# A decoder layer on one core: the loop over the steps, run by registers on five engines, is written out

## The chip, the cores and the metric

The kernel runs on one core of one Trainium2 chip. A core has five engines that run their own instruction streams: TensorE (PE; its weight loads are listed as PEld), VectorE (DVE), ScalarE (ACT), GpSimd (POOL) and SyncE (SP, which here only issues DMA transfers). They meet through semaphores: an instruction may wait until a semaphore has reached a value, and adds one to another when it is done. The metric is the device time of one execution, in microseconds (us).

## The reference

x is 16 sequences of 256 rows of 512 elements, float32. Three blocks follow one another, each added to x:

```
x = x + r * rmsnorm(h) @ Wo       # h: linear recurrence over the 256 rows, from
                                  # f = sigmoid(n(x) @ Wf), c = silu(n(x) @ Wc); r = silu(n(x) @ Wr)
x = x + out_w @ relu(layernorm(softmax(theta(ctx) . phi(n(x))) . g(n(x)))) + ctx
x = x + n(x) @ ternary(ffn_w) + bias
```

n is a layernorm over the 512 elements of a row. The products are done in float32 accuracy by splitting each operand into a high and a low part (`_hi`, `_lo`) and multiplying high by high, low by high and high by low.

## The kernel before

A step `i` handles two sequences. In step `i` the first block (gates, scan, product with Wo) runs for the pair `i`, while the second and third blocks run for the two sequences of the pair before, `n0 = 2i - 2` and `n1 = 2i - 1`. There are 8 pairs, so the program is `start()`, steps 1 to 7 and `tail()`. On each engine a hand-written list `step(i, more)` gives the order of its work. Steps 1 to 6 are run by a hardware loop (`Fori`), in which `i` lives in a register; step 7 is written out behind it with `i = 7` as a Python number and with `more=False`, which leaves out the work for a next pair.

Every wait is made against a count that grows with the step, as `t * KT + (e + 1)`. Inside `Fori` this is an expression of the register, and the program holds an instruction that computes it (listed as REGISTER_ALU or ISA in the order of instructions) ahead of the instruction that waits. In `start()`, step 7 and `tail()` the counts are constants. SP computes its DMA addresses in the loop in the same way.

The passage that the prediction speaks of lies at the end of a step, from the last product with Wo to the first projections of the next sequence:

- PE L1273 (`mean_sq`) gives the mean square of the recurrence's output; DVE L1931 and POOL L539 (`norm_m`, a power of -0.5) make the scale of it.
- DVE L1939 (`residual_1`, twice) adds the first block to x and sums the rows; DVE L1946 (`mean_b`) makes the mean.
- ACT L853 (twice) sums the squares of the rows; DVE L1951 (`variance_b`), POOL L539 (`norm_b`) and DVE L1957 (`shift_b`) make the two numbers of the layernorm.
- ACT L861 (`fn`) normalises the rows, ACT L872 (`fx_high`) rounds them to the high part, and PE L1279 (`g_high`, `phi_high`) multiplies them.
- On POOL the two subtractions L327 (`ctx_low`, 128x512 elements each) stand right behind the L539 of `norm_b`. They wait for ACT L881 (`ctx_high`).

After it, ACT L890 (`gt_copy`) copies the product g out of PSUM when PE L1284 is done, and PE L1340 transposes it; ACT L895 makes `ph_hi` and DVE L1977 makes `ph_lo` for PE L1370. In the third block's part of the step DVE L1926 makes the low part that PE L1261 waits for.

Of the kernel before, what the change touches and what calls it, by code (L numbers as in the profile page):

```python
# [83 lines left out]
def build(nc, x, ctx_in, wr, wf, wc, wo, ln_scale, theta_w, theta_b, phi_w, phi_b, g_w, g_b,  # L84
# [3 lines left out]
    PAIRS = B // 2  # L88
# [20 lines left out]
    with stack:  # L109
# [168 lines left out]
        for line in LAST:  # L278
            shared, total = sem("last_" + line.split()[0]), 0
            for word in line.split():  # L280
                name, _, number = word.partition("*")
                last[name], before[name] = shared, total
                total += int(number or 1)
# [127 lines left out]
        def _(sp):  # L411
# [74 lines left out]
            def start():  # L486
                load_x(0)
                load_weight(prob[:, :, :], rows(wf), w_here[F])
                load_weight(fin[:, :, :], rows(wc)[:, 2:4, :], w_here[C][1])
                load_weight(cx[:, :, :], rows(wc)[:, 0:2, :], w_here[C][0])  # L490
                load_weight(res[:, :, :], rows(wr), w_here[R])
                load_ffn()
                load_projection(0)
                load_x(1)
                load_projection(1)
                load_projection(2)
                first_ctx()
                load_out_w()
                load_wide()
                load_wo()  # L500
                first_res(0)
                first_res(1)

            def step(i, more):
                n0, n1 = i * 2 - 2, i * 2 - 1
                load_next(i, more)
                load_ctx(SA, n1)
                load_res(n0, 0)
                store(SA, n0)
                load_ctx(SA, i * 2)  # L510
                store(SA, n1)
                load_res(n1, 1)
# [3 lines left out]
                store(SB, n1)  # L516

            start()
            with sp.Fori(1, PAIRS - 1) as i:
                step(i, True)  # L520
            step(PAIRS - 1, False)
            tail(2 * PAIRS - 2, 2 * PAIRS - 1)
# [4 lines left out]
        def _(pool):  # L527
# [118 lines left out]
            def start():  # L646
                constants()
                norm_x(0)
                up0_product_c(0, 0)
                even_g(0, 0)  # L650
                up0_product_f(0, 0)
                up0_product_c(0, 1)
                up0_product_f(0, 1)
                up0_product_c(0, 2)
                norm_x(1)
                up0_product_f(0, 2)
                even_g(0, 1)
                up0_product_c(0, 3)
                up0_product_f(0, 3)
                top_up(0, 4)  # L660
                top_up(0, 5)
                top_up(0, 6)
                top_up(0, 7)
                top_down(0, 6)
                top_down(0, 5)
                top_down(0, 4)
                down_product(pool, 0, 3)
                down_join(pool, 0, 3)
                sum_sq(0, 1)
                even_g(0, 2)  # L670
                even_g(0, 3)
                sum_sq(0, 2)
                sum_sq(0, 3)
                norm_m(0)
                ctx_low(SA, 0, 1)
                ctx_low(SA, 0, 0)
                norm_b(0, 0)
                norm_b(1, 1)

            def step(i, more):  # L680
                n0, n1 = i * 2 - 2, i * 2 - 1
                ctx_plus(SA, n0, 0, 0)
                even_g(i, 0)
                ctx_plus(SA, n0, 0, 1)
                even_g(i, 1)
                up0_product_c(i, 0)
                up0_product_f(i, 0)
                up0_product_c(i, 1)
                up0_product_f(i, 1)
                even_g(i, 2)  # L690
                norm_t(SA, n0)
                if more: norm_x(i + 1)
                up0_product_c(i, 2)
                fin_sum(SA, n0, 0, 0)
                fin_sum(SA, n0, 0, 1)
                up0_product_c(i, 3)
                up0_product_f(i, 2)
                norm_c(SA, n0)
                up0_product_f(i, 3)
                ctx_low(SA, n1, 0)  # L700
                ctx_plus(SA, n1, 1, 0)
                ctx_plus(SA, n1, 1, 1)
                up_join(pool, i, 1)
                up_product_f(pool, i, 1)
                top_up(i, 4)
                top_up(i, 5)
                top_up(i, 6)
                even_g(i, 3)
                top_up(i, 7)
                norm_t(SA, n1)  # L710
                top_down(i, 6)
                top_down(i, 5)
                top_down(i, 4)
                fin_sum(SA, n1, 1, 0)
                down_product(pool, i, 3)
                down_join(pool, i, 3)
                norm_c(SA, n1)
                sum_sq(i, 1)
                sum_sq(i, 2)
                fin_sum(SA, n1, 1, 1)  # L720
                sum_sq(i, 3)
                norm_m(i)
                norm_b(i * 2, 0)
                ctx_low(SA, i * 2, 1)
                ctx_low(SA, i * 2, 0)
                norm_b(i * 2 + 1, 1)
# [14 lines left out]
                norm_c(SB, n1)  # L741

            start()
            with pool.Fori(1, PAIRS - 1) as i:
                step(i, True)
            step(PAIRS - 1, False)
            tail(2 * PAIRS - 2, 2 * PAIRS - 1)
# [3 lines left out]
        def _(act):  # L751
# [433 lines left out]
                square_c(SB, n1, 1, 1)  # L1185

            start()
            with act.Fori(1, PAIRS - 1) as i:
                step(i, True)
            step(PAIRS - 1, False)  # L1190
            tail(2 * PAIRS - 2, 2 * PAIRS - 1)
# [3 lines left out]
        def _(pe):  # L1195
# [303 lines left out]
            def start():  # L1499
                transpose_x(0, 0)  # L1500
                transpose_x(0, 1)
                transpose_x(0, 2)
                gates(0, 0, 1)
                transpose_x(0, 3)
                gates(0, 1, 7)
                mean_abs()
                gates(0, 8, 24)
                turn_projections(0)
                gates(0, 32, 10)
                turn_projections(1)  # L1510
                gates(0, 42, 2)
                turn_wq(0)
                turn_wq(1)
                gates(0, 44, 2)
                transpose_x(1, 0)
                turn_wq(2)
                transpose_x(1, 1)
                turn_wq(3)
                gates(0, 46, 2)
                transpose_x(1, 2)  # L1520
                beta_product()
                gates(1, 0, 2)
                mix_high(0, 0, 1)
                mix_high(0, 0, 0)
                mix_high(0, 1, 1)
                transpose_x(1, 3)
                mix_high(0, 1, 0)
                gates(1, 2, 3)
                mix_low(0, 0, 0)
                gates(1, 5, 1)  # L1530
                mix_low(0, 0, 1)
                gates(1, 6, 3)
                mix_high(0, 2, 0)
                mix_high(0, 2, 1)
                mean_sq(0, True)
                mix_low(0, 1, 0)
                gates(1, 9, 1)
                mix_high(0, 3, 0)
                mix_low(0, 2, 0)
                mix_low(0, 1, 1)  # L1540
                mix_low(0, 3, 0)
                gates(1, 10, 1)
                mix_high(0, 3, 1)
                mix_low(0, 2, 1)
                gates(1, 11, 1)
                mix_low(0, 3, 1)
# [227 lines left out]
                feed_low(SB, n1, 1)  # L1774

            start()
            with pe.Fori(1, PAIRS - 1) as i:
                step(i, True)
            step(PAIRS - 1, False)
            tail(2 * PAIRS - 2, 2 * PAIRS - 1)  # L1780
# [3 lines left out]
        def _(dve):  # L1784
# [660 lines left out]
                residual_3(SB, n1, 1)  # L2445

            start()
            with dve.Fori(1, PAIRS - 1) as i:
                step(i, True)
            step(PAIRS - 1, False)  # L2450
            tail(2 * PAIRS - 2, 2 * PAIRS - 1)
# [27 lines left out]
```

## Time and profile before

| | |
|---|---|
| median of 3 runs | 759.72 us (758.12 to 760.42) |
| the profiled execution, its own time | 759.9 us |
| its span, first to last instruction | 758.1 us |
| TensorE busy | 708.2 us, 93% |
| VectorE busy | 629.5 us, 83% |
| ScalarE busy | 447.4 us, 59% |
| GpSimd busy | 371.9 us, 49% |
| mean granted TensorE clock | 0.992 of full |

Busy time counts matrix, vector and scalar instructions, not register instructions, branches or the issue of DMA transfers, so what the change takes away stands in none of these numbers. TensorE is busy nearly all the time in the middle of the program and has gaps in the first 5% and the last 15%.

### The profile page before, as it was taken

The page shows a single profiled execution, that of the slowest core. Times are in us where ns is not written, and L with a number is a line of the kernel's source. Part 1 is how long each engine was busy: PE and PEld are TensorE (multiplying, and loading weights), DVE is VectorE, ACT ScalarE, POOL GpSimd, SP SyncE. Part 2 cuts the span into 40 slices and gives each one's busy share as a digit, 9 for nine tenths or more (in the row PEclk, how much of TensorE's full clock was granted, in tenths as well). Part 3 has the DMA queues.
Part 4 walks back from the last instruction along what each step waited for, and adds up shares of the span by engine and source line. Part 5 has one row for each costly group of instructions (what it writes and reads, how often), then busy time and mean ns, then how long its engine had stood idle before and what let it go on. Part 6 is the DMA issues. An engine that isn't in the chain of part 4 may idle for free.

```text
span 758.1 us, 11747 instructions
## 1 busy us (share of the span) xinstructions
PE 708.2 (93%) x3298; PEld 551.8 (73%) x3298; DVE 629.5 (83%) x1399; ACT 447.4 (59%) x907; POOL 371.9 (49%) x502
## 2 busy tenths in 40 slices
PE   1988999999999999999999999999999999988886
PEld 1766877877777777787777777777777877766564
DVE  4987698996999788996989968997889958888796
ACT  4554666656756486565666477564855656644764
POOL 1144347554466446654475544564466534754422
PEclk9999999999999999999999999999999999998999
DMA  8441303013031301113030120303011120302002
GB/s 227 128 132 29 83 1 84 1 41 99 0 83 28 98 12 55 28 28 111 0 83 0 50 89 0 83 28 106 5 55 28 28 83 1 83 14 70 1 1 56
DMA packets 15864, 40.40 MB, mean 53 GB/s; under 512 B 4192, under 2 KB 4704, under 8 KB 15840
## 3 DMA queue, kind: packets, MB, share of 16 engines
q1 hardware_dynamic: 13376, 39.07, 18.7%
q10 hardware_dynamic: 2464, 1.06, 0.8%
q8 instruction: 10, 0.16, 0.1%
q14 instruction: 14, 0.11, 0.1%
HBM read 31.73 MB, written 8.39 MB: 53 GB/s over the span
## 4 chain that ended last, share of the span: by engine, by line
PE 42%; DVE 23%; issue 16%; ACT 8%; POOL 8%; DMA 2%; DVEq 1%; ACTq 0%; POOLq 0%; SPq 0%
PE z L1232 6%; PE z L1235 5%; PE z L1238 5%; POOL fs L603 4%; PE work L1388 4%; DVE cs L1899 2%; DMA x_in<-in_x_dram 2%; PE work L1370 2%; PE work L1394 2%; POOL per_row L539 2%; PE work L1395 2%; PE work L1376 2%; PE work L1400 2%; ACT gt L931 2%; PE work L1367 2%
## 5 line engine op out<-in xcount | busy, mean ns | idle before, releaser
L539 POOL TENSOR_TENSOR per_row<-per_row,minus_half 128x2 f32<-128x2 f32 (+1 forms) x47 | 41.2, 878 | 123.2 <-DVE per_row L1951 67.2
L913 ACT ACTIVATE prob<-work,per_row 128x512 f32<-128x512 f32 x60 | 40.5, 686 | 32.8 <-DVE per_row L1996 32.8
L603 POOL TENSOR_TENSOR fs<-fs 128x512 f32<-128x512 f32 x24 | 37.9, 1577 | 41.6 <-ACT fs L838 41.6
L853 ACT ACTIVATE gt<-res,per_row 128x512 f32<-128x512 f32 x32 | 22.9, 715 | 59.1 <-DVE per_row L1946 58.8
L1232 PE MATMUL z<-xt_hi,wf_hi 128*128 128x512 f32 x128 | 54.4, 425 | 0.0
L1232 PE MATMUL z<-xt_hi,wr_hi 128*128 128x512 f32 x128 | 53.0, 414 | 0.0
L1232 PE MATMUL z<-xt_hi,wc_hi 128*128 128x512 f32 x128 | 51.7, 404 | 0.0
L1238 PE MATMUL z<-xt_lo,wf_hi 128*128 128x512 f32 x128 | 50.6, 396 | 0.7 <-DVE xt_lo L1860 0.7
L1255 PE MATMUL work<-wo_hi,pt_hi 128*128 128x512 f32 x128 | 50.9, 397 | 0.1
L1235 PE MATMUL z<-xt_hi,wr_lo 128*128 128x512 f32 x128 | 50.9, 398 | 0.0
L1238 PE MATMUL z<-xt_lo,wr_hi 128*128 128x512 f32 x128 | 50.8, 397 | 0.0
L1256 PE MATMUL work<-wo_lo,pt_hi 128*128 128x512 f32 x128 | 50.7, 396 | 0.0
L1235 PE MATMUL z<-xt_hi,wf_lo 128*128 128x512 f32 x128 | 50.6, 396 | 0.0
L1235 PE MATMUL z<-xt_hi,wc_lo 128*128 128x512 f32 x128 | 50.6, 395 | 0.0
L1238 PE MATMUL z<-xt_lo,wc_hi 128*128 128x512 f32 x128 | 50.5, 394 | 0.0
L559 POOL TENSOR_TENSOR tt<-fs,cs 128x256 f32<-128x256 f32 x32 | 24.1, 753 | 50.3 <-ACT fs L829 29.9
L625 POOL TENSOR_TENSOR cx<-cx,res 128x512 f32<-128x512 f32 x30 | 47.9, 1609 | 0.6
L919 ACT ACTIVATE pt_hi<-work 128x512 fp32r<-128x512 f32 x60 | 33.6, 600 | 24.5 <-PE work L1388 24.5
L644 POOL TENSOR_TENSOR fin<-res,bias_bc 128x512 f32<-128x512 f32 x30 | 41.7, 1398 | 12.4 <-DVE res L2067 11.0
L551 POOL TENSOR_TENSOR gs<-gs,cs 128x256 f32<-128x256 f32 x32 | 24.5, 766 | 43.8 <-DVE cs L1866 43.8
L1261 PE MATMUL work<-wo_hi,pt_lo 128*128 128x512 f32 x128 | 39.1, 407 | 2.9 <-DVE pt_lo L1926 2.9
L2011 DVE TENSOR_TENSOR pt_lo<-work,pt_hi 128x512 fp32r<-128x512 f32 x60 | 39.6, 684 | 1.2
(284 smaller groups left out, 2278.1 us busy)
## 6 DMA issues: line engine op xcount, KB each, us to landing
res<-in_x_dram SPq DMA_DIRECT2D x32, 256.0 KB, 4.0
cx<-in_ctx_dram SPq DMA_DIRECT2D x30, 256.0 KB, 3.7
out_dram<-fin SPq DMA_DIRECT2D x30, 256.0 KB, 3.1
x_in<-in_x_dram SPq DMA_DIRECT2D x14, 512.0 KB, 7.0
x_in<-in_x_dram ACTq DMA_DIRECT2D x2, 512.0 KB, 6.7
prob<-in_L_attn_Wf_dram SPq DMA_DIRECT2D x1, 1024.0 KB, 9.7
res<-in_L_attn_Wr_dram SPq DMA_DIRECT2D x1, 1024.0 KB, 13.1
prob<-in_L_ffn_weight_dram SPq DMA_DIRECT2D x1, 1024.0 KB, 5.5
```

The costliest lines, as they stand in the source:

```text
L539: pool.tensor_tensor(out_ap, in_ap, minus_half[:, 0:width], ALU.pow).then_inc(done, 1)
L603: pool.tensor_tensor(fs[:, 0, :], fs[:, 0, :], fs[:, e, :], ALU.add).then_inc(hsq_done, 1)
L625: pool.tensor_tensor(u.cx[:, s, :], u.cx[:, s, :], res[:, b * ST + s, :], ALU.add).then_inc(u.cx_done, 1)
L644: pool.tensor_tensor(u.fin[:, s, :], res[:, b * ST + s, :], bias_bc[:, :], ALU.add).then_inc(u.fin_done, 1)
L913: act.activation(u.prob[:, k, :], u.scores[k][:, :], ACT.Exp, bias=u.nmax[:, k:k + 1], accum_out=u.rsum[:, k:k + 1]).then_inc(u.exp_done, 1)
L1232: pe.matmul(bank[:, :], w_hi[m][:, k, cut], xt_hi[:, k, :], start=(k == 0), stop=False)
L1235: pe.matmul(bank[:, :], w_lo[m][:, k, cut], xt_hi[:, k, :], start=False, stop=False)
L1238: mm = pe.matmul(bank[:, :], w_hi[m][:, k, cut], xt_lo[:, k, :], start=False, stop=(k == KT - 1))
L1255: pe.matmul(Y[q][:, :], rh_hi[:, k, cut], wo_hi[:, k, :], start=(k == 0), stop=False)
L1256: pe.matmul(Y[q][:, :], rh_hi[:, k, cut], wo_lo[:, k, :], start=False, stop=False)
L1261: mm = pe.matmul(Y[q][:, :], rh_lo[:, k, q * P:(q + 1) * P], wo_hi[:, k, :], start=False, stop=(k == KT - 1))
L2011: dve.tensor_tensor(u.pt_lo[:, k, :], u.turned[k][:, :], f32(u.pt_hi[:, k, :]), ALU.subtract)\
```

## The change

On each of the five engines the hardware loop becomes a Python loop. The six bodies are written one behind another, with `i` a number, so every wait value and DMA address is a constant, and the register instructions and the branch are gone. The matrix, vector, scalar and DMA instructions, their order and their semaphores stay. The program gets longer: without register instructions, PE's has 2649 matmuls where it had 1008, DVE's some 1230 instructions where it had some 490. The diff is the same line five times, for `sp`, `pool`, `act`, `pe` and `dve`:

```
             start()
-            with dve.Fori(1, PAIRS - 1) as i:
+            for i in range(1, PAIRS - 1):
                 step(i, True)
             step(PAIRS - 1, False)
             tail(2 * PAIRS - 2, 2 * PAIRS - 1)
```

DVE at the end of a step, before the change; L1962 and L1950 compute wait values, and L2448 is the loop:

```order
L1962 REGISTER_ALU
L1965 TENSOR_TENSOR pt_lo<-tt,pt_hi 128x512 [waits fx_hi_done] x2
L1950 ISA
L1951 TENSOR_SCALAR per_row<-per_row 128x2 [waits b_sq_done]
L2448 REGISTER_ALU
L2448 COMPARE_AND_BRANCH
```

DVE at the end of step 1, after the change; the work of the next step follows without a branch:

```order
L1946 TENSOR_SCALAR per_row<-per_row 128x2 [waits x1_done]
L1965 TENSOR_TENSOR pt_lo<-tt,pt_hi 128x512 [waits fx_hi_done] x2
L1951 TENSOR_SCALAR per_row<-per_row 128x2 [waits b_sq_done]
L1787 BN_STATS a_raw<-x_in 128x6 [waits x_here] x2
L1977 SCALAR_TENSOR_TENSOR ph_lo<-work,cols,ph_hi 128x512 [waits ph_hi_done]
L1983 SCALAR_TENSOR_TENSOR th_lo<-work,cols,th_hi 128x512 [waits th_hi_done]
```

The two instructions that compute wait values, the loop's own register instruction and its branch are gone. The two BN_STATS are the first work of a step and stood at the loop's head before.

ACT from the end of `start()` into the loop, before the change. Three register instructions stand ahead of L890, and each carries a wait of its own:

```order
L1188 UNCONDITIONAL_BRANCH
L1188 ISA
L76 REGISTER_ALU [waits g_mm]
L76 REGISTER_ALU [waits relu_lo_done]
L889 REGISTER_ALU [waits c_sq_done]
L890 ACTIVATE gt<-work 128x512 [waits b_sq_done]
L895 ACTIVATE ph_hi<-work,cols 128x512 [waits ph_mm]
```

ACT at the end of step 1 and the start of step 2, after the change:

```order
L825 ACTIVATE gs<-fs 128x256 [waits tf_done]
L872 ACTIVATE pt_hi<-tt 128x512 [waits fn_done,wo_mm] x2
L853 ACTIVATE gt,per_row<-res,per_row 128x512 [waits b_sq_done,b_mean_done]
L829 ACTIVATE fs<-fs 128x512 [waits f_less_done]
L853 ACTIVATE gt,per_row<-res,per_row 128x512 [waits b_sq_done,b_mean_done]
L890 ACTIVATE gt<-work 128x512 [waits c_sq_done,b_sq_done,relu_lo_done,g_mm]
L895 ACTIVATE ph_hi<-work,cols 128x512 [waits ph_mm]
```

L890 now has all four waits, with constant values, and no register instruction is between it and L853.

## Rows read from the trace of the kernel before

**Rows 1.** Chain that ended last, in time order: start us, us, what
```profile
...
618.32 1.26 DVE per_row L1957
...
```

**Rows 2.** Waits of the whole program: us in total, times, longest us
```profile
...
PE work L1370 <- DVE ph_lo L1977: 5.3, 7, 0.8
...
PE work L1279 <- ACT pt_hi L872: 4.5, 7, 1.4
...
PEld work L1340 <- issue: 3.0, 6, 0.5
PE work L1261 <- DVE pt_lo L1926: 2.9, 7, 1.1
...
```

**Rows 3.** Timeline, step 3, inside the loop: start us, us, engine, line
```profile
...
347.23 1.02 POOL L539 TENSOR_TENSOR per_row<-per_row,minus_half 128x4 f32<-128x4 f32 x1 [2.59 <-DVE per_row L1931]
...
348.45 0.75 DVE L1939 SCALAR_TENSOR_TENSOR res<-work,per_row,res 128x512 f32<-128x512 f32 x1 [0.70 <-POOL per_row L539]
...
349.91 0.17 DVE L1946 TENSOR_SCALAR per_row<-per_row 128x2 f32<-128x2 f32 x1
...
350.25 0.72 ACT L853 ACTIVATE gt<-res,per_row 128x512 f32<-128x512 f32 x1 [7.79 <-DVE per_row L1946]
...
352.75 0.17 DVE L1951 TENSOR_SCALAR per_row<-per_row 128x2 f32<-128x2 f32 x1 [2.66 <-ACT gt L853]
...
353.17 0.70 POOL L539 TENSOR_TENSOR per_row<-per_row,minus_half 128x2 f32<-128x2 f32 x1 [4.92 <-DVE per_row L1951]
...
353.84 2.55 POOL L327 TENSOR_TENSOR cz_lo<-cx,cz_hi 128x512 fp32r<-128x512 f32 x2
353.90 1.25 DVE L1957 SCALAR_TENSOR_TENSOR per_row<-per_row 128x2 f32<-128x2 f32 x1 [0.99 <-POOL per_row L539]
...
355.19 1.52 ACT L861 ACTIVATE tt<-res,per_row 128x512 f32<-128x512 f32 x2 [0.43 <-DVE per_row L1957]
...
357.59 0.50 PE L1279 MATMUL work<-pt_hi,pj_hi 128*128 128x512 f32 x1 [0.48 <-ACT pt_hi L872]
...
```

**Rows 4.** Timeline, same passage of step 7, behind the loop, constant waits
```profile
...
698.23 1.02 POOL L539 TENSOR_TENSOR per_row<-per_row,minus_half 128x4 f32<-128x4 f32 x1 [2.58 <-DVE per_row L1931]
...
699.28 0.75 DVE L1939 SCALAR_TENSOR_TENSOR res<-work,per_row,res 128x512 f32<-128x512 f32 x1 [1.13 <-POOL per_row L539]
...
700.75 0.17 DVE L1946 TENSOR_SCALAR per_row<-per_row 128x2 f32<-128x2 f32 x1
...
700.96 0.72 ACT L853 ACTIVATE gt<-res,per_row 128x512 f32<-128x512 f32 x1 [7.48 <-DVE per_row L1946]
...
702.73 0.17 DVE L1951 TENSOR_SCALAR per_row<-per_row 128x2 f32<-128x2 f32 x1 [1.81 <-ACT gt L853]
702.98 0.70 POOL L539 TENSOR_TENSOR per_row<-per_row,minus_half 128x2 f32<-128x2 f32 x1 [3.74 <-DVE per_row L1951]
...
703.71 0.16 DVE L1957 SCALAR_TENSOR_TENSOR per_row<-per_row 128x2 f32<-128x2 f32 x1 [0.81 <-POOL per_row L539]
...
703.88 1.28 POOL L327 TENSOR_TENSOR cz_lo<-cx,cz_hi 128x512 fp32r<-128x512 f32 x1 [0.20 <-ACT cz_hi L881]
...
```

**Rows 5.** Timeline of ScalarE, L890 in step 4
```profile
...
360.51 0.60 ACT L890 ACTIVATE gt<-work 128x512 f32<-128x512 f32 x1 [0.52 <-PE work L1284]
...
```

**Rows 6.** Timeline of ScalarE, L890 in step 7
```profile
...
624.69 0.60 ACT L890 ACTIVATE gt<-work 128x512 f32<-128x512 f32 x1 [0.29 <-PE work L1284]
...
```

**Rows 7.** DMA queues from 95 to 181 us, the loop's first pass: packets, MB
```profile
...
q8 instruction: 4, 0.07, 0.3%
q14 instruction: 5, 0.04, 0.2%
...
```

**Rows 8.** DMA queues from 181 to 632 us, the later passes: the one queue
```profile
...
q1 hardware_dynamic: 6112, 20.45, 16.3%
...
```

**Rows 9.** Timeline, the passage of Rows 3 in the loop's first pass
```profile
...
176.17 0.17 DVE L1951 TENSOR_SCALAR per_row<-per_row 128x2 f32<-128x2 f32 x1 [2.66 <-ACT gt L853]
...
176.80 0.70 POOL L539 TENSOR_TENSOR per_row<-per_row,minus_half 128x2 f32<-128x2 f32 x1 [5.12 <-DVE per_row L1951]
...
```

More of the change, by code:

```diff
@@ L518, in _ @@
             start()
-            with sp.Fori(1, PAIRS - 1) as i:
+            for i in range(1, PAIRS - 1):
                 step(i, True)
@@ L743, in _ @@
             start()
-            with pool.Fori(1, PAIRS - 1) as i:
+            for i in range(1, PAIRS - 1):
                 step(i, True)
@@ L1187, in _ @@
             start()
-            with act.Fori(1, PAIRS - 1) as i:
+            for i in range(1, PAIRS - 1):
                 step(i, True)
@@ L1776, in _ @@
             start()
-            with pe.Fori(1, PAIRS - 1) as i:
+            for i in range(1, PAIRS - 1):
                 step(i, True)
@@ L2447, in _ @@
             start()
-            with dve.Fori(1, PAIRS - 1) as i:
+            for i in range(1, PAIRS - 1):
                 step(i, True)
```

## The prediction

> **What bounds the kernel now.** I read the busy times first, then the waits, then the timeline of one passage twice: in a step inside the loop, where the change applies, and in step 7, which has the same code with constants already. That pair is the heart of this prediction, since the program holds its own experiment.
>
> TensorE is busy 93% of the span, so the change can only pay where TensorE stands idle in steps 1 to 6 and is waiting for a chain that contains register instructions. The steps repeat almost exactly: the same small DVE instruction L1957 starts at 353.90 [rows 3] and, three steps later, at 618.32, where it stands in the chain that ended last with 1.26 us [rows 1]; a step takes 264.42 / 3 = 88.14 us. The waits name four places where TensorE stops once in each step [rows 2]: L1370 for `ph_lo` (5.3 us in 7 times), L1279 for the normalised rows (4.5 us in 7 times, of which one of 1.4 lies in step 7, leaving 3.1 / 6 = 0.52 us a step), L1261 for DVE L1926 (2.9 us in 7 times, 0.41 each), and the weight load ahead of L1340 (3.0 us in 6 times: the six steps of the loop, and none in step 7). The last is "issue": the profile finds no engine that it waited for. The whole prize is therefore below 5.3 + 3.1 + 2.9 + 3.0 = 14.3 us; most register instructions are computed while an engine is busy with the instruction ahead, and cost nothing.
>
> **The change, part by part.**
>
> *Register instructions on the chain to L1279.* The chain goes PE, POOL L539, DVE L1939, L1946, ACT L853, DVE L1951, POOL L539, DVE L1957, ACT, PE. Each engine on it is idle when its turn comes, so an instruction that first has to compute its wait value is late. From start to start, inside the loop [rows 3] and in step 7 [rows 4]: L539 to L1939 is 348.45 - 347.23 = 1.22 us against 699.28 - 698.23 = 1.05; L1946 to L853 is 350.25 - 349.91 = 0.34 against 700.96 - 700.75 = 0.21; L1951 to L539 is 353.17 - 352.75 = 0.42 against 702.98 - 702.73 = 0.25. Constants save 0.17 + 0.13 + 0.17 = 0.47 us in each of the six steps.
>
> *What the chain does next.* In the loop POOL starts L327 at 353.84 and DVE starts L1957 at 353.90; L1957 handles 128x2 elements and takes 1.25 us, ending at 355.15, within 0.02 us of the end of the first L327 (two take 2.55, one about 1.29) [rows 3]. In step 7 the DVE instruction starts at 703.71, before L327 at 703.88, and takes 0.16 us [rows 4]. So the two exclude each other while L327 runs, and L1957 loses by 0.06 us. After the change L1957 is earlier by 0.47. L327 waits for ACT L881, which stands behind L853, and so is earlier by the first two terms alone, 0.30. The order turns: L1957 leads by 0.47 - 0.30 - 0.06 = 0.11 us, and by 703.88 - 703.71 = 0.17 in step 7, which has the same chain. It then ends at about 353.90 - 0.47 + 0.16 = 353.59 in place of 355.15. ACT is next, and sat idle for 0.43 us until L1957 was done [rows 3]; its work ahead of that moves forward by up to 0.30, as L853 does. The input of L1279 comes 0.43 to 0.73 us earlier. TensorE's delay there, the 0.52 idle and some 0.1 for the slow first matmul after it (0.50 us long [rows 3]), closes: 0.63 us. Bounds: 0.30 us if the order doesn't turn (then L1957 still ends with L327, which is earlier by 0.30), 0.63 if it does. I take 0.63, six times: 3.8 us. The Trainium skill ("SBUF — State Buffer", section "SBUF: two separate sides") has the rule behind the sentence on L1957: VectorE and GpSimd share a pair of ports, whoever starts first holds it for the whole instruction, and the other fully blocks. The trace agrees, with 1.25 us against 0.16.
>
> *The three register instructions ahead of L890.* ACT is idle 0.52 us after L1284 in the loop [rows 5] and 0.29 in step 7 [rows 6]. L1340 follows L890, so the 0.23 us falls out of TensorE's wait there, of 0.5 us as the weight load sees it [rows 2]. Six times: 1.4 us. `ph_lo` behind it has other matmuls as cover in this half of the step.
>
> *L1370 and L1261.* Both wait for DVE, which comes out of a row of long instructions (0.7 to 2.3 us), and while these run the register instructions behind them are done. L1370 waits in step 7 as well, with constants: the 7 waits of 5.3 us include it and the longest is 0.8, so the constants do not remove it [rows 2]. I take nothing. Bounds for L1261: it may close (0.41 x 6 = 2.5 us gained) or grow by as much as it is, since it lies between VectorE and GpSimd instructions that exclude one another as above and can fall otherwise.
>
> *The branch.* It runs beside the instruction ahead on TensorE, ScalarE and GpSimd; on DVE it delays two BN_STATS, whose result nobody waits for soon, and `ph_lo` behind them, which waits for ACT anyway. Nothing taken. *SP's addresses:* no wait of TensorE for a DMA transfer stands among [rows 2]; nothing.
>
> *Longer code.* The loop's first pass fetched its instructions: 4 packets on one instruction queue and 5 on another between 95 and 181 us [rows 7]. From 181 to 632 us, the view of the queues lists q1 alone, no fetch at all [rows 8]. After the change each of the five later passes fetches like the first. What that costs, the first pass shows: there L1951 to L539 took 176.80 - 176.17 = 0.63 us [rows 9] against 0.42 [rows 3]. That is 0.21 us on the path in this step. For the other fetches of a step I see no such loss on TensorE. With the chain to L1279 closed by a margin of some 0.1 us, part of such a loss is hidden. I take 0.15 us in each of five passes: 0.8 us. Bounds: 0, and 0.21 for each of the 9 packets, 5 x 9 x 0.21 = 9.5 us, if all of them fell on the path.
>
> The Trainium skill ("Runtime: NRT & Kernel Launch", section "Instruction fetch mechanics") says that a taken branch whose target is outside the window forces a fetch, and that straight code is streamed with the crossing mostly hidden. By that rule each of the five backward branches would cost a fetch and the change would give it back. The trace doesn't agree with the first half: no fetch stands in [rows 8]. With the second half it does.
>
> **Sum:** 3.8 + 1.4 - 0.8 = 4.4 us. The profiled execution took 759.9 us, 0.2 above the median of the runs; 759.9 - 4.4 = 755.5, and against the median 755.3. I say 755.4.
>
> **The rivals.**
>
> *The order doesn't turn* (2 in 10): L1957 stays behind L327. For it: the lead is only 0.11 us, and a fetch of 0.21 on POOL or ACT eats it. Then 6 x 0.30 + 1.4 - 0.8 = 2.4 us, 757.4, at the edge of what can be measured.
>
> *TensorE gains little, since another wait takes over* (1.2 in 10): TensorE arrives 0.8 us earlier in each step at the next place, L1370 or L1261, and waits there for a DVE that has not moved. For it: DVE is busy 83%. Against: DVE's row of work before both places starts from a TensorE result, so it moves with it. Time 758.5 to 760.
>
> *VectorE and GpSimd fall out better at L1261 too* (1 in 10): 2.5 us more, 752.9.
>
> *Slower, by fetches on TensorE* (0.8 in 10): a step of TensorE holds 4 packets [rows 7]. In the loop's first pass they were hidden. If the stream can't run ahead and a crossing exposed a part of the fetch, 5 x 4 = 20 crossings would pay; above (3.8 + 1.4) / 20 = 0.26 us each the kernel gets slower, and at 0.5 us each it is 759.7 - 5.2 + 10 = 764.5.
>
> *The forecast itself* (5 in 10), with 754 to 756.5 as its own range. The change does do what it says: the order of the instructions shows no register instruction left.
>
> **How the numbers follow.** Differences under 0.3% (2.3 us; below 757.4) can't be told from no change. Faster: the forecast (0.48), the better rival (0.10), half of the first (0.10): 0.68. Same: the rest of the first rival, the second and some of the forecast's tail: 0.25. Slower: 0.07. The range from 752.6 to 759.0 leaves out the slow case, the worst of the takeover and what lies beyond the better one, 2 in 10.
>
> **What the profile of the changed kernel would show.** L1957 at 0.16 us in steps 1 to 6, starting before L327; no wait of L1279 for ACT L872 outside step 7; no "issue" wait at L1340; distances of 1.05, 0.21 and 0.25 us as in [rows 4]; L1370's wait as before; instruction packets all along, some 45 more. A step would take 88.14 - 0.63 - 0.23 + 0.15 = 87.43 us. The prediction is wrong if L1957 still takes 1.25 us, if L1261 or L1370 waits longer by what L1279 saves, or if TensorE shows new gaps with no releaser.

## The result and the profile after

| | before | after |
|---|---|---|
| median of the runs | 759.55 us (758.12 to 760.42, 4 runs) | 751.71 us (751.58 to 752.65, 4 runs) |
| profiled execution, its own time | 759.9 us | 752.65 us |
| its span | 758.1 us | 750.8 us |

The ratio is 0.9901, with a 95% interval of 0.9884 to 0.9919: 7.8 us faster by the medians, 7.3 us between the two profiled spans. The prediction said 4.4 us faster, 755.4, with a range down to 752.6. So the direction was right and the time lies just outside the range, on the good side.

The waits of the whole program after the change (us in total, times, longest) answer to [rows 2]:

```profile
PE work L1370 <- DVE ph_lo L1977: 4.9, 7, 0.7
...
PE work L1261 <- DVE pt_lo L1926: 1.9, 6, 0.3
...
PE work L1279 <- ACT pt_hi L872: 1.4, 1, 1.4
```

L1279 waits only once, in step 7, where 4.5 us in 7 times stood before. The weight load of L1340 has no "issue" wait left; it waits for ACT L890, 1.5 us in 8 times and 0.2 at most, where 3.0 and 0.4 us stood before. L1370 waits nearly as before. L1261 looks 1.0 us better, but that is its one wait of 1.1 us in step 7, outside the change, and TensorE loses the same 1.0 us just ahead of it, at L1447 and L1456, which in this run fall into a stretch of low granted clock (0.53 of full from 678 to 684 us). In steps 1 to 6 L1261 waits 0.3 us each time in both kernels; the prediction's 0.41 had averaged step 7 in. The passage of [rows 3] in step 3 of the changed kernel (start us, us, engine, line):

```profile
349.97 0.17 DVE L1951 TENSOR_SCALAR per_row<-per_row 128x2 f32<-128x2 f32 x1 [2.52 <-ACT gt L853]
...
350.22 0.70 POOL L539 TENSOR_TENSOR per_row<-per_row,minus_half 128x2 f32<-128x2 f32 x1 [4.44 <-DVE per_row L1951]
...
350.95 0.16 DVE L1957 SCALAR_TENSOR_TENSOR per_row<-per_row 128x2 f32<-128x2 f32 x1 [0.81 <-POOL per_row L539]
...
351.12 2.56 POOL L327 TENSOR_TENSOR cz_lo<-cx,cz_hi 128x512 fp32r<-128x512 f32 x2 [0.21 <-ACT cz_hi L881]
...
352.02 1.51 ACT L861 ACTIVATE tt<-res,per_row 128x512 f32<-128x512 f32 x2
...
354.48 0.43 PE L1279 MATMUL work<-pt_hi,pj_hi 128*128 128x512 f32 x1
```

It now reads like [rows 4]: L1951 to L539 is 0.25 us, L1957 starts 0.17 us ahead of L327 and takes 0.16 us, ScalarE's L861 no longer waits for it, and L1279 no longer waits for L872. Three steps later L1957 starts again:

```profile
612.36 0.16 DVE L1957 SCALAR_TENSOR_TENSOR per_row<-per_row 128x2 f32<-128x2 f32 x1 [0.81 <-POOL per_row L539]
```

(612.36 - 350.95) / 3 = 87.14 us a step, where it was 88.14 and 87.43 was predicted. ScalarE's L890 in step 4 is idle 0.29 us behind L1284, as in [rows 6] and not as in [rows 5]:

```profile
357.11 0.60 ACT L890 ACTIVATE gt<-work 128x512 f32<-128x512 f32 x1 [0.29 <-PE work L1284]
```

The queues from 181 to 632 us, which answer to [rows 8] (packets, MB, share of 16 engines):

```profile
q1 hardware_dynamic: 6112, 20.45, 17.4%
q8 instruction: 16, 0.26, 0.2%
q14 instruction: 21, 0.17, 0.1%
```

37 instruction packets where there was none: the fetches came, somewhat fewer than the 45 predicted, but no gap on TensorE goes with them.

**Where the 7.3 us of the spans lie.** I lined up TensorE's matmuls of both traces, 3298 in each. Per step: 0.63 us at L1279; 0.23 ahead of L1340 and 0.05 between its transposes; some 0.1 each at the first L1434, at L1370 and in a slow matmul behind a wait, less 0.14 of new slow ones; together 1.00, six times 6.0. The loop's first pass gives 0.3 more, which it had lost ([rows 9]). The start is 0.2 slower, and the tail behind the last step 1.15 us shorter: 6.0 + 0.3 - 0.2 + 1.15 = 7.25. The tail's code is the same in both kernels. Before, its passage reads:

```profile
710.50 1.29 POOL L625 TENSOR_TENSOR x_in<-x_in,res 128x512 f32<-128x512 f32 x1
710.53 1.27 DVE L1957 SCALAR_TENSOR_TENSOR per_row<-per_row 128x2 f32<-128x2 f32 x1
...
711.72 0.74 DVE L1983 SCALAR_TENSOR_TENSOR th_lo<-work,cols,th_hi 128x512 fp32r<-128x512 f32 x1
...
712.52 0.74 PE L1376 MATMUL work<-ph_hi,th_lo 128*128 128x512 f32 x2 [0.85 <-DVE th_lo L1983]
```

and after:

```profile
704.34 1.33 POOL L625 TENSOR_TENSOR x_in<-x_in,res 128x512 f32<-128x512 f32 x1
704.35 0.15 DVE L1957 SCALAR_TENSOR_TENSOR per_row<-per_row 128x2 f32<-128x2 f32 x1
...
704.42 0.74 DVE L1983 SCALAR_TENSOR_TENSOR th_lo<-work,cols,th_hi 128x512 fp32r<-128x512 f32 x1
...
705.32 0.63 PE L1376 MATMUL work<-ph_hi,th_lo 128*128 128x512 f32 x2
```

It is the same race, of L1957 against a GpSimd instruction that shuts it out when it goes first, but here against L625: 0.03 us behind L625 it takes 1.27 us, 0.01 us behind it 0.15, and TensorE's L1376 comes a microsecond earlier.

### The profile page after: what moved, and what is told of

It is laid out like the page before. It is cut to its first block, busy times and chain, and to the rows that moved or that the text cites. A ratio compares the mean times of both kernels' runs of the same rounds, so it can differ in the third digit from the quotient of the medians.

```text
span 750.8 us, 10753 instructions
## 1 busy us (share of the span) xinstructions
PE 706.9 (94%) x3298; PEld 553.7 (74%) x3298; DVE 627.3 (84%) x1399; ACT 447.3 (60%) x907; POOL 373.5 (50%) x502
## 4 chain that ended last, share of the span: by engine, by line
PE 61%; DVE 22%; issue 8%; ACT 5%; DMA 2%; POOL 2%; DVEq 1%; ACTq 0%; POOLq 0%
PE z L1232 8%; PE z L1235 8%; PE z L1238 8%; PE work L1388 4%; PE work L1261 3%; PE work L1255 3%; PE work L1256 3%; DVE cs L1899 2%; DMA x_in<-in_x_dram 2%; PE work L1394 2%; PE work L1370 2%; PE work L1395 2%; PE work L1400 2%; PE work L1376 2%; ACT gt L931 2%
## 5 line engine op out<-in xcount | busy, mean ns | idle before, releaser
L539 POOL TENSOR_TENSOR per_row<-per_row,minus_half 128x2 f32<-128x2 f32 (+1 forms) x47 | 42.2, 898 | 115.6 <-DVE per_row L1951 60.8
L603 POOL TENSOR_TENSOR fs<-fs 128x512 f32<-128x512 f32 x24 | 38.4, 1598 | 41.3 <-ACT fs L838 41.3
L853 ACT ACTIVATE gt<-res,per_row 128x512 f32<-128x512 f32 x32 | 22.9, 717 | 57.2 <-DVE per_row L1946 56.9
L625 POOL TENSOR_TENSOR cx<-cx,res 128x512 f32<-128x512 f32 x30 | 48.0, 1610 | 0.5
L644 POOL TENSOR_TENSOR fin<-res,bias_bc 128x512 f32<-128x512 f32 x30 | 41.7, 1400 | 11.6 <-issue 5.8
L1261 PE MATMUL work<-wo_hi,pt_lo 128*128 128x512 f32 x128 | 39.1, 407 | 2.0 <-DVE pt_lo L1926 1.9
```

The costliest lines, as they stand in the source:

```text
L539: pool.tensor_tensor(out_ap, in_ap, minus_half[:, 0:width], ALU.pow).then_inc(done, 1)
L603: pool.tensor_tensor(fs[:, 0, :], fs[:, 0, :], fs[:, e, :], ALU.add).then_inc(hsq_done, 1)
L625: pool.tensor_tensor(u.cx[:, s, :], u.cx[:, s, :], res[:, b * ST + s, :], ALU.add).then_inc(u.cx_done, 1)
L644: pool.tensor_tensor(u.fin[:, s, :], res[:, b * ST + s, :], bias_bc[:, :], ALU.add).then_inc(u.fin_done, 1)
L1261: mm = pe.matmul(Y[q][:, :], rh_lo[:, k, q * P:(q + 1) * P], wo_hi[:, k, :], start=False, stop=(k == KT - 1))
```

## The experiments

The theory from the prediction: the gain is the turned order of L1957 and L327 plus the register instructions ahead of L890, and fetching costs a little. The rivals: it is the branch or the loop as such; it takes all the constants together; fetches cost nothing. Unless a base is named, each kernel is the one before with the edit shown, and the ratios are to the kernel before, run on the same chip.

**One engine at a time.** e1 writes out only GpSimd's loop, e2 all but GpSimd's, e3 only ScalarE's, each by this line on the engines concerned:

```diff
-            with pool.Fori(1, PAIRS - 1) as i:
+            for i in range(1, PAIRS - 1):
```

> Only GpSimd's loop is written out; the other four engines keep theirs. Main theory: of the gain of 1.0 us a step, the larger part comes from the order in which L1957 and L327 start, and the 0.17 us that GpSimd's own register instruction costs ahead of L539 is enough to turn it: in the loop L1957 would start at about 353.73 in place of 353.90, and L327 at 353.84 as before. L1957 then takes 0.16 us in steps 1 to 6, ScalarE's L861 starts about 0.4 us earlier, and the gain is 0.4 to 0.5 us a step, 2.5 to 3 us in all, about 757; L1340 still shows its issue wait. Rival: the turn needs the constants of all engines (0.47 us), L1957 stays at 1.25 us, and the time is within 0.5 us of before.

> The loop is written out on SyncE, ScalarE, TensorE and VectorE; GpSimd keeps its loop. Main theory: L1957 comes 0.30 us earlier, and L327, which follows L539 on GpSimd, comes 0.30 us earlier too, so their order stays: L1957 at 1.25 us in steps 1 to 6. The gain is 0.30 at L1279 and 0.23 at L1340 in each step, 3.2 us in all, and up to 1.15 us more in the tail if L1957 falls ahead of L625 there: 755 to 756.5. Rival: the turned order isn't what gives the gain (or turns here too): 752 to 753, as with all five.

> Only ScalarE's loop is written out. Main theory: the issue wait ahead of L1340 goes (0.23 us a step), L853 follows L1946 in 0.21 in place of 0.34 us (0.13 a step), L1957 still takes 1.25 us; 6 x 0.36 = 2.2 us faster, about 757.4. Rival: the wait at L1340 comes from TensorE's own register instructions, and nothing is gained but 0.13 a step: 758.8.

| kernel | median us | ratio, 95% interval | step us | L1957 in steps 1 to 6 |
|---|---|---|---|---|
| e1, GpSimd alone | 754.54 | 0.9958 [0.9941, 0.9975] | 87.43 | 0.16 |
| e2, all but GpSimd | 756.26 | 0.9966 [0.9953, 0.9979] | 87.67 | 1.25 |
| e3, ScalarE alone | 758.90 | 0.9994 [0.9979, 1.0009] | 87.98 | 1.25 |

In e1, GpSimd's constants alone turn the order, in step 3:

```profile
349.32 0.69 POOL L539 TENSOR_TENSOR per_row<-per_row,minus_half 128x2 f32<-128x2 f32 x1 [4.74 <-DVE per_row L1951]
350.05 0.16 DVE L1957 SCALAR_TENSOR_TENSOR per_row<-per_row 128x2 f32<-128x2 f32 x1 [0.81 <-POOL per_row L539]
...
350.23 1.30 POOL L327 TENSOR_TENSOR cz_lo<-cx,cz_hi 128x512 fp32r<-128x512 f32 x1 [0.21 <-ACT cz_hi L881]
```

TensorE gains 0.54 us at L1279, 0.09 at L1434 and 0.07 at L1370, and nothing at L1340. The expectation had left out the last two, and was 2 us too pessimistic. In e2 the order stays:

```profile
352.06 0.70 POOL L539 TENSOR_TENSOR per_row<-per_row,minus_half 128x2 f32<-128x2 f32 x1 [4.62 <-DVE per_row L1951]
352.73 1.29 POOL L327 TENSOR_TENSOR cz_lo<-cx,cz_hi 128x512 fp32r<-128x512 f32 x1
352.79 1.25 DVE L1957 SCALAR_TENSOR_TENSOR per_row<-per_row 128x2 f32<-128x2 f32 x1 [0.99 <-POOL per_row L539]
```

and TensorE gains exactly the 0.30 us at L1279 that the prediction gave as its lower bound, and 0.27 at L1340, less 0.1 of new slow matmuls. One engine's loop decides between them. e3 gained 0.14 at L1279 and 0.22 ahead of L1340 as expected, but lost some 0.2 of it again in matmuls a little further on; 2.2 us was expected and 0.2 came (1.0 by the steps, which the interval allows). A term that is right at its place is not yet a gain.

**Loops of one pass, of two passes.** e4 and e5 keep the body in a loop but cut the loop, here e5:

```diff
-            with pool.Fori(1, PAIRS - 1) as i:
-                step(i, True)
+            for k in range(1, PAIRS - 1, 2):
+                with pool.Fori(k, k + 2) as i:
+                    step(i, True)
```

> Each engine's loop of six passes is written as six loops of one pass: the waits are still against registers that each pass counts up, but the code is as long as in the change, so that its instructions are fetched anew in each pass. It keeps the six ends of a loop too. Main theory: fetching costs nothing that can be measured, and the whole gain comes from the constants: within 1 us of before, with some 15 or more instruction packets on each instruction queue and L1957 at 1.25 us. Rival (the prediction's term): 0.15 us for each of five passes, 0.8 us slower, or more if the fetches fall on TensorE's path. A second rival: the branch back, and not the constants, cost the time; then this kernel is faster than before by some of the 7.8 us.

> Each engine's loop of six passes becomes three loops of two passes, one behind the other; the register waits stay (no loop here has its counter fixed when the program is built). Steps 1, 3 and 5 are then first passes, whose instructions are fetched, and steps 2, 4 and 6 run instructions that have just run. This puts the register instructions and the fetches apart. Main theory: a fetched step and a repeated one take the same time within 0.05 us, both about 88.15 us, L1957 takes 1.25 us in all of them, and the total is that of before within 1 us. Rival 1 (the prediction's term): fetched steps are 0.15 to 0.2 us longer. Rival 2: the branch back costs something, so a step that ends with one is longer by that.

e4 measured 752.58 us (0.993, 0.9912 to 0.9948), with 32 and 26 instruction packets in the whole program (31 and 26 in the changed kernel), a step of 87.13 us, and L1957 at 0.16. At first sight the second rival has won. But the trace shows no register instruction ahead of any wait: a counter that takes one value was a constant when the program was built. So e4 is not what its expectation took it for. It is the changed kernel with six ends of a loop on each engine, and it shows that these cost nothing that can be told (0.9 us by medians of different comparisons, nothing in the length of a step). With one pass each, none of its branches goes back to the loop's head. The register instructions and the fetches were left to e5, which keeps all register instructions: 757.11 us, 0.9981 (0.9969 to 0.9993). Its steps are 88.16, 88.10, 87.67, 87.60 and 87.61 us, from one first L1957 to the next; every second step is fetched anew, and the last two differ by 0.01. From 269 to 632 us, where the kernel before fetches nothing:

```profile
q8 instruction: 7, 0.11, 0.1%
q14 instruction: 9, 0.07, 0.1%
```

Fetching costs nothing that shows. Nor does the branch back: it is taken in every second step (TensorE's record of it is 0.22 us long when taken and 0.08 when not), and the last three steps lie within 0.07 us of each other. But why are the later steps 0.54 us shorter, with their registers? The race turned here too. This is step 2, in the first of the three loops, and then step 3, in the second (four lines of code more, so L1957 is L1961, L1951 is L1955 and L539 is L540):

```profile
264.63 0.17 DVE L1955 TENSOR_SCALAR per_row<-per_row 128x2 f32<-128x2 f32 x1 [2.66 <-ACT gt L855]
265.05 0.70 POOL L540 TENSOR_TENSOR per_row<-per_row,minus_half 128x2 f32<-128x2 f32 x1 [4.92 <-DVE per_row L1955]
265.72 1.29 POOL L327 TENSOR_TENSOR cz_lo<-cx,cz_hi 128x512 fp32r<-128x512 f32 x1
265.78 1.24 DVE L1961 SCALAR_TENSOR_TENSOR per_row<-per_row 128x2 f32<-128x2 f32 x1 [0.99 <-POOL per_row L540]
...
352.82 0.17 DVE L1955 TENSOR_SCALAR per_row<-per_row 128x2 f32<-128x2 f32 x1 [2.66 <-ACT gt L855]
353.15 0.70 POOL L540 TENSOR_TENSOR per_row<-per_row,minus_half 128x2 f32<-128x2 f32 x1 [4.83 <-DVE per_row L1955]
353.88 0.16 DVE L1961 SCALAR_TENSOR_TENSOR per_row<-per_row 128x2 f32<-128x2 f32 x1 [0.90 <-POOL per_row L540]
353.91 1.31 POOL L327 TENSOR_TENSOR cz_lo<-cx,cz_hi 128x512 fp32r<-128x512 f32 x1
```

The same register instructions take 0.42 us from L1955 to L540 in the first loop and 0.33 in the other two, in fetched and repeated passes alike. Those 0.09 us are enough: L1961 wins by 0.03.

**The order alone.** e9 and e13 keep every loop and register and add one GpSimd instruction between L539 and L327, on a spare buffer of 128x4 (e9) or 128x128 elements (e13):

```diff
                 norm_b(i * 2, 0)
+                pool.memset(spare[:, :], 0.0)
                 ctx_low(SA, i * 2, 1)
```

> The kernel before, loops and register waits and all, with one thing added: GpSimd sets a spare 128x4 buffer to zero between L539 (norm_b) and L327 (ctx_low), so that L327 starts at least 0.1 us later. Theory: what turned was only the order of L1957 and L327, which hangs on 0.06 us; L1957 then takes 0.16 us in steps 1 to 6 with the registers still there, TensorE's delay at L1279 closes by 0.5 us a step, and the total is some 3 us under before, about 756. Rival: the added instruction delays VectorE or the chain behind L327 by as much, or the order holds for another reason: 759, or later.

> As the kernel with the spare memset between L539 and L327 (before, with its loops and registers), but the memset sets 128x128 elements in place of 128x4. The small one took 0.10 us and let L327 start 0.703 us after L539 where it had been 0.667; L1957 starts 0.731 after L539 and still took 1.29 us. Theory: L327 now starts 0.8 us or more after L539, L1957 goes first and takes 0.16 us in steps 1 to 6 with all registers there, a step takes 87.6 us in place of 88.15, and the total is 3 us under before, 755.5 to 756.5. Rival: the memset itself shuts VectorE out, L1957 ends with the memset or with L327, and nothing or less than 1 us is gained.

e9: 759.27 us, 1.0007 (0.9995 to 1.0018), in a step of its trace (L1959 is L1957 here, L328 is L327):

```profile
355.34 0.10 POOL L725 MEMSET spare<- 128x4 f32 x1
355.39 1.30 POOL L328 TENSOR_TENSOR cz_lo<-cx,cz_hi 128x512 fp32r<-128x512 f32 x1
355.42 1.29 DVE L1959 SCALAR_TENSOR_TENSOR per_row<-per_row 128x2 f32<-128x2 f32 x1 [0.98 <-POOL per_row L540]
```

The memset overlaps its neighbours, so L327 moved by only 0.04 us and L1957 still started 0.03 us behind it: this run couldn't test the theory. e13: **755.04 us, 0.9952 (0.9938 to 0.9966)**, a step of 87.6 us:

```profile
351.84 0.70 POOL L540 TENSOR_TENSOR per_row<-per_row,minus_half 128x2 f32<-128x2 f32 x1 [4.92 <-DVE per_row L1953]
352.49 0.20 POOL L725 MEMSET spare<- 128x128 f32 x1
352.57 0.16 DVE L1959 SCALAR_TENSOR_TENSOR per_row<-per_row 128x2 f32<-128x2 f32 x1 [0.99 <-POOL per_row L540]
352.65 1.30 POOL L328 TENSOR_TENSOR cz_lo<-cx,cz_hi 128x512 fp32r<-128x512 f32 x1
```

A useless instruction of 0.2 us that delays GpSimd by 0.15 us makes the kernel 3.7 us faster: half of what the whole change gives, with all the code of the loop as it was. The rival, that the memset itself shuts VectorE out, is ruled out: L1957 ran its 0.16 us while the memset was still running for most of them.

**The tail, and repeats.** e10 is the kernel before again, e8 the change again, beside the other runs.

> The kernel before once more, unaltered, for its trace. In the profiled run of before, L1957 in the tail (behind the last step) took 1.27 us and the tail was 1.1 us longer than in the change; six other kernels whose tail is the same code show 0.15 us there, one shows 1.27. Theory: this order is decided anew in each run by some 0.03 us, and this run is likelier to show 0.15 us, with a tail of 53.3 us from the first L1957 of step 7 to the end. Rival: the loop puts the tail in the slow order each time: 1.27 us again, 54.4 us.

> The change once more, unaltered, beside the other three. All theories: 751.7 us, 0.3 us to either side, L1957 at 0.16 us in steps 1 to 6. It tells whether L1957 in the tail takes 0.15 us again, where the profiled run of before had 1.27 us in the same code.

e10 took 758.99 us, and its tail reads

```profile
710.73 1.34 POOL L625 TENSOR_TENSOR x_in<-x_in,res 128x512 f32<-128x512 f32 x1
710.75 0.15 DVE L1957 SCALAR_TENSOR_TENSOR per_row<-per_row 128x2 f32<-128x2 f32 x1
```

with 53.24 us from the first L1957 of step 7 to the end, against 54.38 in the first profile of before. So one and the same program shows both orders; of the sixteen traces only two have the slow one, that of before and that of e7. The change doesn't cause it, and 1.15 of the 7.3 us between the two profiled spans are luck of the first profile. e8 measured 752.35 us, 0.9909 (0.9891 to 0.9926), with L1957 at 0.15 in the tail: the difference of the medians, 7.8 us in the result and 6.7 us here, is a better figure for the change than that of two profiled spans.

**What is left to gain.** Two waits with constants remain in each step: L1370 (0.85 us late) and L1261 (0.48 us late). e6 and e7 move VectorE's instructions of the changed kernel, e7 being

```diff
-                up_left(i, 1)
                 phi_low(SA, n1)
                 theta_low(SA, n1)
+                up_left(i, 1)
```

and e6 the same with `theta_low` left behind `up_left`.

> The change, with one more: in the second half of a step VectorE does L1977 (ph_lo) ahead of L1899 instead of behind it. In the trace of the change L1370 starts 0.85 us late in each step, since L1899 takes 2.30 us beside GpSimd's L625 in place of 0.68 and L1977 waits behind it. Theory: L1977 starts at about 477.4 in place of 478.85 in step 5 and L1370 is on time, but L1899 is held up instead, L1983 (th_lo) behind it comes 0.3 us later or more, and L1376 waits up to 0.9 us: within 1 us of the change. Rival: L1376 has cover and the whole 0.85 us a step is gained: 5 to 6 us faster than the change, about 746.

> As the kernel with L1977 moved ahead of L1899, but with L1983 (th_lo) moved ahead of it too. Theory: L1370 and L1376 are both on time, 0.85 us a step is gained at L1370 in steps 1 to 7, 5 to 6 us, about 746, and the delay goes to L1899 and to GpSimd's L370 behind it, whose result is wanted only some 5 us later. Rival: the later L1899 delays the chain through L370, L363, L356, which ends in L1261's wait (0.48 us a step), so that this wait grows by what L1370's shrinks: within 1 us of the change.

e6: 756.40 us (0.9967, 0.9952 to 0.9982), 4 us worse than the change: L1370's wait went and L1376 took it over with more, 8.8 us in 7 times. The changed kernel, step 5:

```profile
476.62 2.30 DVE L1899 SCALAR_TENSOR_TENSOR cs<-fs,cs 128x1016 f32<-128x1016 f32 x1
...
478.85 0.74 DVE L1977 SCALAR_TENSOR_TENSOR ph_lo<-work,cols,ph_hi 128x512 fp32r<-128x512 f32 x1
...
479.64 0.50 PE L1370 MATMUL work<-ph_lo,th_hi 128*128 128x512 f32 x1 [0.69 <-DVE ph_lo L1977]
```

and e7:

```profile
475.77 0.75 DVE L1977 SCALAR_TENSOR_TENSOR ph_lo<-work,cols,ph_hi 128x512 fp32r<-128x512 f32 x1 [0.70 <-ACT ph_hi L895]
476.71 0.75 DVE L1983 SCALAR_TENSOR_TENSOR th_lo<-work,cols,th_hi 128x512 fp32r<-128x512 f32 x1 [0.18 <-ACT th_hi L901]
...
477.14 0.39 PE L1370 MATMUL work<-ph_lo,th_hi 128*128 128x512 f32 x1
477.37 1.21 DVE L1899 SCALAR_TENSOR_TENSOR cs<-fs,cs 128x1016 f32<-128x1016 f32 x1
```

Both matmuls are on time, but 0.25 us comes back at the next L1367 and 0.47 at L1388, which waits for the row maxima behind L1899. The step is 86.93 us, 0.22 shorter: 751.03 us (0.9892, 0.9871 to 0.9912), 1.3 us under the change measured beside it, at the edge of what can be told. By its median it is the fastest kernel of the study.

> The change, with GpSimd's L644 (fin_sum, 1.3 us) moved behind the sum_sq that follows it in a step. In the change L1261 still starts 0.48 us late in each step, waiting for L1926 on VectorE, which stands beside GpSimd's work. Theory: the move takes L644 out of L1926's way and L1261's wait goes: up to 7 x 0.48 = 3.4 us faster than the change, about 748.5. Rival: L644 isn't what L1926 waits for; the sum is only later, and the time is that of the change within 0.5 us, or L1261 waits longer.

> The change, with L1977 and L1983 moved ahead of L1899 as before, L1989 (g_lo) moved behind the first two L1996 (row_max), and a small GpSimd memset in the tail ahead of L625, which lets L1957 go first there. Theory: L1388's wait of 0.5 us a step, which the moved L1899 brought, closes as the first L1996 come 0.6 us earlier, and the tail is 53.3 us each time: 0.5 x 6 = 3 us faster than the version with L1977 and L1983 moved alone, 748. Rival: L1899 holds the first L1996 as before, and the gain is only what the tail gives, 751 to 750.3.

> The version with L1977 and L1983 ahead of L1899 (751.0 us), with a 128x4 memset on GpSimd in the tail between L327 and L625. Theory: L1957 in the tail goes first in every run, by some 0.05 us, the tail is 53.3 us and the slow order (1.1 us more) no longer occurs: 750.0 to 750.7. Rival: the memset delays L625 too little or costs as much as it gives: 751.0, with L1957 at 1.27 us in some runs.

e11, 752.38 us: L1926 still takes 1.78 us beside L603 in place of L644. Whichever GpSimd instruction stands there costs the same, so the rival was right. e12, 755.74 us: with g_lo later, L1367 behind it waits 1.3 us in each step, a chain that I hadn't followed. e14, 751.19 us: L1957 in the tail took 0.15 us in the profiled run and L1376 came 1.1 us earlier than in e7, and yet that run's tail was 54.5 us: seven matmuls further on ran at the low level of the clock (granted 0.61 from 720 to 724 us) and gave it back. L1957 also started as close to the GpSimd instruction as without the memset, 0.01 us behind it, so the memset gave no lead; the median tells e14 from neither version.

## Why the prediction was right in kind and too small

- **The chain to L1279, 3.8 us: right.** 0.63 us a step, and the order turned. e1, e2 and e13 show it separately: with the order turned and registers left, 0.55 a step; with constants and the order left, 0.30. The prediction put both bounds near these values. The lead came out at 0.17 us, as in step 7, and not at 0.11: with constants L539 is done before ScalarE's L881, and L327 then waits 0.21 us for L881, where in [rows 3] it followed L539 without idle time. The Trainium skill ("SBUF — State Buffer", section "SBUF: two separate sides") says that of a VectorE instruction with two inputs in SBUF, as L1957 is, and a GpSimd instruction that reads SBUF, whichever starts first holds the shared ports. The traces agree in kind: ahead of L327 by 0.17 us, and still by 0.02 to 0.03 (e5), L1957 takes 0.16 us, and 0.06 us behind it 1.25. By the recorded starts the line is not exactly at zero, since L1957 also went first when 0.01 to 0.02 us behind.
- **L890 and L1340, 1.4 us: right and a little small.** 0.28 us a step, 1.7 in all. e3 shows that alone it would mostly have been lost further on.
- **Longer code, -0.8 us: the step that failed.** It rested on one late L539 in the loop's first pass [rows 9]. e5 fetches in steps 3 and 5 and neither is longer. In e2 and e5, where GpSimd still has its loop, the same 0.2 us stand in the first pass of the first loop only, and with constants L539 follows in 0.25 us in every fetched pass. What I took for the price of a fetch is a price of the first pass of that loop; what causes it stays open. The term should have been nothing, and the first pass a gain of 0.3. The program grows by even more than is stated ahead of the prediction: a step has 408 matmuls in the trace, so five more copies are some 2,000, not 1,641 (2649 - 1008). Of the Trainium skill's two statements ("Runtime: NRT & Kernel Launch", section "Instruction fetch mechanics"), the traces bear out that straight code is streamed with its cost hidden. The other is on a branch whose target is outside the window; that [rows 8] shows no fetch does not contradict it, as the prediction had it, since the loop's code may have been inside.
- **L1370 and L1261, the branch, SP: put at nothing, in fact 0.5 us.** Some 0.1 us a step came at L1370, nothing at L1261, and 0.1 at L1434, a place that the prediction doesn't name, from GpSimd's constants (e1). Less 0.14 of new slow matmuls and with the other small ones it is 0.5 us in all.
- **The tail: not foreseen.** 1.15 us between the two profiles, in code that the change doesn't touch. The prediction's sum was made against a profile in which that race had been lost, by 0.03 us. This is luck of the two profiles and no part of the change.

Sum of the terms by what they measured: 3.8 + 1.7 + 0.5 + 0.3 (the first pass) - 0.2 (the start) + 1.15 (the tail) = 7.25 us, for 4.4 predicted. The miss is 0.8 for the fetches, 0.3 for the first pass, 0.8 for small terms (0.3 of it at L1340), and 1.15 less 0.2 for what differs from run to run. Without what differs, the traces give the change 6.3 us; where the rest of the 6.7 and 7.8 us of the medians lies, they don't show.

## What to carry to other kernels

A register instruction of a few hundredths of a microsecond ahead of a wait is cheap by itself; look for the places where it decides which of two engines goes first, since there it costs 0.5 us a step. Before counting on such a race, list every place where the same pair of engines meets, also outside the code that is changed, with its lead. And a code variant that differs by one engine, or by one dummy instruction, tells such a race from the other explanations.

## What the runs showed of the hardware

- The race is decided by the start, to a few hundredths of a microsecond: L1957 took its 0.15 or 0.16 us when it started 0.03 us ahead of GpSimd (e5) and also 0.01 to 0.02 behind (the tails after and in e10), and 1.27 to 1.29 when 0.03 behind (before's tail, e9). Beside a GpSimd memset of 0.20 us it was not held up at all (e13).
- The same two register instructions cost 0.42 or 0.33 us from L1951 to L539 in two copies of the same loop (e5). Nothing in the source differs; why is open.
- Single runs differ in the tail by the clock too. In e1, TensorE's granted clock is below full there, in the changed kernel not (both from the table of windows: stretch, us, busy, granted clock):

```profile
720.00:724.00 4.00, 2.46 (x9) 0.72 0.00 0
```

```profile
720.00:724.00 4.00, 2.46 (x14) 1.00 0.00 0
```

  A mean of 0.72 is a stretch partly at the lower of the two levels, 1.2 GHz. Seven matmuls start 0.43 us apart in place of 0.235, and the tail is 1.2 to 1.3 us longer. From 710 to 722 us TensorE was busy for 9.1 us in e1 and 9.2 in the changed kernel; why only one of them lost clock stays open. The traces of e3, e12 and e14 have the same dip.
- The start differs too: the first L1957 lies between 88.6 us (e1) and 92.0 us (e9) in the sixteen traces. So a difference of a microsecond or two between two profiled spans says little about an edit in the steps; the length of a step does.
